# Transfers, part of the scaling and the residual's parts moved in a two-layer decoder: first rows of maxima, the change of layers, and three probability slots in the second layer

## The chip, the cores and the metric

One Trainium2 chip. The same program runs on its 8 cores, each on its own sequence (8 sequences of 512 positions, width 512, float32). The metric is the device time in microseconds of the slowest core, and the median of the runs shown.

## What is computed

Per core: self attention with rotary embedding, then cross attention over a context, then a small feed-forward block, each followed by a residual and a layer norm. Cut to what matters:

```python
x = layernorm(x + attn(x, Wq,bq, Wk,bk, Wv,bv, W0,b0))    # rope on q and k, 16 heads of 32, softmax
x = layernorm(x + xattn(x, ctx, Wq, Wk, Wv, Wo))          # 16 heads of 32, softmax, no biases
s = x @ Win + bin; h = relu(s[...,None]*W1 + b1); g = (h*W2).sum(-1) + b2
x = layernorm(x + g @ Wout + bout)
```

## The kernel before

The kernel is written by hand for the five engines, with semaphores and no planner: each engine's block below is its program order. Every float32 operand of a dense product is split in a high part (fp32r) and a low part (value minus high), and a product is made of three (hi·hi, hi·lo, lo·hi). Such a split is one activation (`Identity`) on ScalarE and one subtraction on GpSimd or VectorE.

Heads lie in 16 slots (`s` or `slot`), four to a group `g`. Scores need contraction over 96 rows (three parts of 32), so keys and queries are copied by DMA from their tiles into `k_stack` and `q_stack`: `stack_first_keys`, `stack_queries`, `stack_first_queries`, `stack_keys`, three DMAs of 128 KB for every two slots. All DMAs are issued by SyncE (SP), in program order, and each `wait_ge` there holds back all that is queued behind it. Two more rows of the stacks, 96 and 97, carry ones on the side of the keys and the negated row maxima on that of the queries, so that a score comes out with its maximum subtracted.

An attention layer runs like this:

- The lead: TensorE makes plain scores for slots 0 to 5 (`max_scores`, L1243) into two PSUM pairs `X`, VectorE reduces them (`reduce`, L926), and after slot 3 the group's maxima are transposed (`turn_max`, L1255), negated and split (`negate`, L936, L937) and written by `max_rows` (L340) into rows 96 and 97 of `q_stack`. Value products fill TensorE between them.
- `attention`: 16 steps `n` = 4·g + kt (`KT` = 4 blocks of keys). A step makes four scores (L1360) into the two banks `G`; ScalarE exponentiates each into a slot of probabilities (`p_tile`, L701); TensorE multiplies the step before by the values (`weighted`, L1269). Group g's first step waits for that group's `max_rows`. Maxima for later slots run six steps ahead.
- The softmax sums: GpSimd adds the first two steps of a group (L502) and, for 4, 3, 2 of the heads of groups 0, 1, 2, the third (L514); VectorE adds the third for the rest (L973) and the fourth of group 2 (L983); TensorE sums over partitions with a matrix of ones (`sums`, `sum_rest`, L1285), one step into the next group. VectorE takes the sums and inverts them (L948 to L954), GpSimd scales groups 0 and 1 (`scale_out`, L486), ScalarE makes the high part (`round_out`, L664), VectorE the low part (`low_out`). `copy_out` (L654) frees the accumulator of outputs: it may overwrite `o_raw` only after the scaling of the group before has read it, and `weighted` of a new group waits for it.
- The slots of probabilities rotate over four tiles in both layers; in the second layer the fourth is `res`, which also holds the residual. So there `x_hi` (`residual_high`, L811) and `x_lo` (L584) must both be taken from `res` before step 3.

The places that the change touches, in order of time: (1) SP's issue order from about 16 us on, up to `max_rows(SELF, 1)`: first keys and queries, then ones (L367) and bias rows (L370), `a_bo` (L371), the 1 MB load of `a_wo` into `acc` (L375), more keys and queries, `b_v` (L378), and `max_rows`; (2) the scaling of group 0 on GpSimd, ahead of the third additions of group 1, and `round_out(layer, 0)` on ScalarE in step 8; (3) `turn_max` of group 3 in step 10; (4) between the layers: key units `unit(CROSS, 0..3)`, the output rows with their norm (`output`, `ln_scalars`, `normalised`), their transposition (`turn`, `round_turned`, `low_turned`), the value products, the query units 4 to 7, SP's stacking, and the 1 MB load of `c_wo` (`load_raw("o1")`); (5) the second layer's slots and the residual's parts.

Of the kernel before, what the change touches and what calls it, by code (L numbers as in the profile page):

```python
# [14 lines left out]
H = 16  # L15
# [41 lines left out]
def dve_heads(g):  # L57

    return NC - pool_heads(g) if g < NGRP - 1 else 0

# [58 lines left out]
def decoder(nc, d):  # L119
    with ExitStack() as ctx:  # L120
# [147 lines left out]
        def p_tile(layer, n):  # L268

            if layer == SELF:  # L270
                return (res, prob[:, 2], prob[:, 0], prob[:, 1])[n % 4]
            return (prob[:, 2], prob[:, 0], prob[:, 1], res)[n % 4]
# [7 lines left out]
        def _(sp):  # L280
# [74 lines left out]
            for t in range(KT):  # L355
                if t:
# [3 lines left out]
            load_raw("v0", d["a_wv"])  # L360

# [4 lines left out]
            sp.wait_ge(const_ready, 8)  # L366
            sp.dma_start(k_stack[96:98, :, :].bitcast(F32),  # L367
                         inv_sum[0:2, :].unsqueeze(1).broadcast_to([2, H, S])).then_inc(ones_rows, 16)
            sp.wait_ge(zeros_ready, 1)
            sp.dma_start(bias_ones[98:100, :].bitcast(F32), inv_sum[0:2, 0:P]).then_inc(ones_rows, 16)  # L370
            sp.dma_start(o_raw[0:1, :], d["a_bo"]).then_inc(bo_in, 16)  # L371

# [5 lines left out]
            sp.dma_start(b_v[:, :], d["a_bv"]).then_inc(b_v_in, 16)  # L378
# [3 lines left out]
            stack_first_keys(SELF, 1, range(1, NC))  # L382
            sp.wait_ge(bo_hi, 1)
# [3 lines left out]
            stack_queries(SELF, 1, range(1, 2))  # L387
# [13 lines left out]
            sp.dma_start(acc[:, :, :], d["c_wq"]).then_inc(q1_raw_in, 16)  # L401
            stack_first_keys(CROSS, 0)
            load_raw("o1", d["c_wo"])
# [30 lines left out]
        def _(pool):  # L434
# [53 lines left out]
            def attention(layer, between):  # L488

                for g in range(NGRP):  # L490
# [16 lines left out]
                    if 0 < g <= POOL_SCALES:  # L507
                        scale_out(layer, g - 1)
                        if g == ALL_ADDED:
                            pool.wait_ge(o_scaled, q)  # L510
                    for c in range(pool_heads(g)):
                        pool.wait_ge(g_evac, GI["score", layer, KT * g + 2, c] + 1)
                        pool.wait_ge(acc_added, acc_count(q, 1, c))
                        pool.tensor_tensor(acc[:, c], acc[:, c], p_tile(layer, KT * g + 2)[:, c],  # L514
                                           ALU.add).then_inc(acc_added, 1)
                        if g == ALL_ADDED:
                            pool.wait_ge(acc_added, acc_count(q, 2, c))
                    between(g)
# [55 lines left out]
            ln_scalars(SELF, (2,))  # L574
            low_queries(1, 2)
            ln_scalars(SELF, (3,))
            low_queries(2, KT)
# [4 lines left out]
            for t in range(QT):  # L582
                pool.wait_ge(res_hi, t + 1)
                pool.tensor_tensor(x_lo[:, t], res[:, t], x_hi[:, t], ALU.subtract).then_inc(res_lo, 1)  # L584

            attention(CROSS, lambda g: None)
# [10 lines left out]
        def _(act):  # L597
# [68 lines left out]
            def attention(layer, between):  # L666
                for n in range(STEPS):
                    g, kt = divmod(n, KT)
                    for c in range(NC):
# [5 lines left out]
                        if layer == CROSS and n == 3 and c == 0:  # L675

                            act.wait_ge(res_lo, QT)
# [7 lines left out]
                        if n >= 4:  # L685

                            g3, kt3 = divmod(n - 4, KT)
                            q3 = NGRP * layer + g3
                            if g3 == ALL_ADDED and kt3 == KT - 1:
                                if c == 0:  # L690
                                    act.wait_ge(o_full, q3 + 1)
                                act.wait_ge(acc_full, NC * layer + c + 1)
                            elif c == 0:
                                act.wait_ge(p_used, used_count(layer, n - 4))
                            if kt3 < 2:
                                act.wait_ge(acc_added, acc_count(q3, 1, c))
                            elif kt3 == 2 and c < pool_heads(g3):
                                act.wait_ge(acc_added, acc_count(q3, 2, c))
                            elif kt3 == 2:
                                act.wait_ge(acc_finished, dve_count(q3, c))  # L700
# [3 lines left out]
                        if n == 2 * KT and c == 1:  # L704
# [90 lines left out]
            round_turned(CROSS, 0, o_hi)  # L795
            normalised(SELF, 3)
            for t in range(1, QT):
                round_turned(CROSS, t, o_hi)
            unit(CROSS, 3)
# [9 lines left out]
            def residual_high(t):  # L809

                act.activation(x_hi[:, t], res[:, t], ACT.Identity).then_inc(res_hi, 1)  # L811

            residual_high(0)
            residual_high(1)

            def between_cross(n):
                if n == 0:
                    residual_high(2)
                    residual_high(3)
# [48 lines left out]
        def _(dve):  # L868
# [241 lines left out]
            for t in range(QT):  # L1110
                output(SELF, t)
            low_cross(1)
            low_cross(2)
            for t in range(QT):
                low_turned(CROSS, t, o_hi, o_lo)
            low_cross(3)
# [51 lines left out]
        def _(pe):  # L1168
# [182 lines left out]
            def attention(layer):  # L1351
                for n in range(STEPS):
# [24 lines left out]
                    for j in range(2):  # L1377
                        if s < H and (n or j):
                            max_scores(layer, s, j)
                        for a in range(1, NGRP):  # L1380
                            if j == 0 and turn_step(a) == n:
                                turn_max(layer, a)
                    for t, group in FILL.get(n, ()):
# [3 lines left out]
                        if group and layer == CROSS:  # L1387
                            add_residual(t)
                for t in range(QT - layer):
# [33 lines left out]
            for t in range(QT):  # L1423
                turn(CROSS, t)
            weights_ready("v1")
            value_products(CROSS, 0, 3 * KT)
# [130 lines left out]
```

## Time and profile before

| | us |
|---|---|
| median of 3 runs (269.21 to 271.48) | 270.62 |
| the profiled execution | 270.46 |
| its span on the slowest core, 4 | 268.7 |
| spans of cores 0, 1, 2, 3 | 263.6, 261.0, 265.5, 262.9 |
| spans of cores 5, 6, 7 | 263.7, 260.1, 265.6 |
| TensorE busy on core 4 | 242.8 (90%) |
| VectorE, ScalarE, GpSimd busy | 185.3, 146.3, 144.7 |

The execution's time lies 1.8 us above the span of its slowest core. A busy TensorE is not one at its peak: matmuls are pipelined, and the clock that it was granted was at half speed in some stretches. Rows of a timeline give the start, the busy time, the engine, the line of the kernel, the operation, its tiles and, in brackets, how long the engine was idle before it and what ended that.

### The profile page before, as it was taken

What the parts mean: (1) busy time and instruction counts of PE and PEld (TensorE: products, weight loads), DVE (VectorE), ACT (ScalarE), POOL (GpSimd) and SP (SyncE); (2) the same over time, 40 slices, a digit from 0 to 9 for tenths busy, and PEclk for the clock granted to TensorE, in tenths of its full rate; (3) what the DMA queues carried; (4) which work ended last, traced back from release to release, by engine and by line L of the source; (5) the groups of instructions that cost most, each with busy time, mean ns of one, the idle gap of its engine ahead of it and who ended that gap; (6) DMA issues with size and microseconds to landing.
All of it is one profiled execution on the core that took longest, in us unless ns stands there. A gap on an engine that the chain in (4) does not pass through costs nothing.

```text
span 268.7 us, 3566 instructions; the slowest of 8 cores (260.1 to 268.7 us)
## 1 busy us (share of the span) xinstructions
PE 242.8 (90%) x1184; PEld 147.8 (55%) x1184; DVE 185.3 (69%) x256; ACT 146.3 (54%) x270; POOL 144.7 (54%) x159
## 2 busy tenths in 40 slices
PE   7989889679799989999999979989999899996981
PEld 7768667444234444345887758735445354564640
DVE  2579899844638979856785237957679788366952
ACT  3555720545448848662576315096577566716452
POOL 2199850709517999440185017269576784507522
PEclk9999999958889999999999979999999999999998
DMA  7996756972640030019008979382000000000004
GB/s 153 323 330 203 164 129 153 251 170 59 181 98 2 2 135 23 2 36 422 15 1 185 272 186 205 93 194 82 2 0 4 1 5 0 0 2 2 0 0 156
DMA packets 12122, 28.50 MB, mean 106 GB/s; under 512 B 4421, under 2 KB 4679, under 8 KB 11208
## 3 DMA queue, kind: packets, MB, share of 16 engines
q1 hardware_dynamic: 12104, 28.28, 39.0%
q8 instruction: 9, 0.15, 0.2%
q14 instruction: 9, 0.07, 0.1%
HBM read 14.44 MB, written 1.05 MB: 58 GB/s over the span
## 4 chain that ended last, share of the span: by engine, by line
PE 49%; DVE 12%; POOL 11%; issue 9%; SPq 6%; ACT 6%; DMA 5%; POOLq 0%; DVEq 0%; ACTq 0%
PE g L1203 9%; PE g L1360 9%; PE o_acc L1269 6%; PE x L1322 6%; PE x L1243 5%; PE s_acc L1285 5%; PE g L1223 4%; POOL acc L514 3%; POOL acc L502 3%; DMA q_stack<-neg_rows 3%; DVE acc L983 2%; DMA prob<-xT 2%; SPq L309 2%; SPq L324 2%; ACT res L714 1%
## 5 line engine op out<-in xcount | busy, mean ns | idle before, releaser
L926 DVE TENSOR_REDUCE neg_max<-x 128x2 f32<-128x1024 f32 x64 | 75.7, 1215 | 30.4 <-PE x L1243 30.3
L701 ACT ACTIVATE prob<-g 128x512 f32<-128x512 f32 x96 | 52.1, 597 | 28.1 <-PE g L1360 27.7
L1360 PE MATMUL g<-q_stack,k_stack 98*128 98x512 f32 x128 | 48.0, 449 | 6.8 <-DMA q_stack<-neg_rows 5.9
L1360 PEld LDWEIGHTS g<-q_stack,k_stack 98*128 98x128 f32 x128 | 22.3, 193 | 42.7 <-ACT prob L701 19.0
L1243 PE MATMUL x<-k_stack,q_stack 96*128 96x512 f32 x128 | 39.4, 410 | 2.9 <-issue 1.8
L1243 PEld LDWEIGHTS x<-k_stack,q_stack 96*128 96x128 f32 x128 | 23.8, 193 | 10.4 <-issue 3.7
L502 POOL TENSOR_TENSOR acc<-res,prob 128x512 f32<-128x512 f32 x16 | 21.5, 1367 | 10.2 <-ACT prob L701 6.3
L1269 PE MATMUL o_acc<-prob,values 128*32 128x512 f32 x192 | 26.4, 623 | 0.2
L701 ACT ACTIVATE res<-g 128x512 f32<-128x512 f32 x32 | 17.4, 595 | 16.4 <-PE g L1360 16.3
L502 POOL TENSOR_TENSOR acc<-prob 128x512 f32<-128x512 f32 x16 | 21.5, 1370 | 8.6 <-PE s_acc L1285 8.5
L514 POOL TENSOR_TENSOR acc<-acc,prob 128x512 f32<-128x512 f32 x18 | 25.8, 1457 | 0.3
L528 POOL TENSOR_TENSOR ln<-bn_mv,eps 128x1 f32<-128x1 f32 x12 | 2.7, 228 | 36.9 <-DVE bn_mv L1017 36.7
L452 POOL TENSOR_TENSOR w_lo<-raw,w_hi 128x512 fp32r<-128x512 f32 x12 | 15.2, 1285 | 11.0 <-ACT w_hi L601 10.9
L1203 PE MATMUL g<-x_hi,w_hi 128*128 128x512 f32 x48 | 19.1, 398 | 1.1 <-ACT values L627 0.8
L1203 PE MATMUL g<-x_hi,w_lo 128*128 128x512 f32 x48 | 18.7, 390 | 0.0
L1203 PE MATMUL g<-x_lo,w_hi 128*128 128x512 f32 x48 | 18.7, 390 | 0.0
L1223 PE MATMUL g<-w_hi,x_hi 128*128 128x512 f32 x32 | 13.0, 405 | 0.8 <-POOL w_lo L452 0.8
L1322 PE MATMUL x<-w_hi,o_hi 128*128 128x512 f32 x32 | 13.1, 411 | 0.0
L1223 PE MATMUL g<-w_hi,x_lo 128*128 128x512 f32 x32 | 12.6, 394 | 0.0
L1223 PE MATMUL g<-w_lo,x_hi 128*128 128x512 f32 x32 | 12.6, 393 | 0.0
L1322 PE MATMUL x<-w_hi,o_lo 128*128 128x512 f32 x32 | 12.6, 392 | 0.0
L1322 PE MATMUL x<-w_lo,o_hi 128*128 128x512 f32 x32 | 12.5, 392 | 0.0
(176 smaller groups left out, 448.2 us busy)
## 6 DMA issues: line engine op xcount, KB each, us to landing
k_stack<-prob SPq DMA_DIRECT2D x42, 128.0 KB, 3.2
q_stack<-o_hi SPq DMA_DIRECT2D x16, 128.0 KB, 4.0
q_stack<-acc SPq DMA_DIRECT2D x14, 128.0 KB, 2.3
prob<-xT SPq DMA_DIRECT2D x4, 256.0 KB, 5.9
prob<-a_wq SPq DMA_DIRECT2D x4, 256.0 KB, 8.9
acc<-rotary SPq DMA_DIRECT2D x2, 512.0 KB, 8.0
res<-rotary SPq DMA_DIRECT2D x2, 512.0 KB, 11.0
raw<-a_wv SPq DMA_DIRECT2D x1, 1024.0 KB, 8.4
```

The lines of the kernel that those rows point to most:

```text
L452: pool.tensor_tensor(w_lo[SLOT[name]][:, k], raw[:, k], w_hi[SLOT[name]][:, k], ALU.subtract).then_inc(raw_lo, 1)
L502: pool.tensor_tensor(acc[:, c], p_tile(layer, KT * g)[:, c], p_tile(layer, KT * g + 1)[:, c], ALU.add).then_inc(acc_added, 1)
L514: pool.tensor_tensor(acc[:, c], acc[:, c], p_tile(layer, KT * g + 2)[:, c], ALU.add).then_inc(acc_added, 1)
L701: act.activation(p_tile(layer, n)[:, c], G[i % NG][:, :], ACT.Exp, scale=SCALE).then_inc(g_evac, 1)
L926: dve.reduce_max(neg_max[:, a % 2, col:col + 2], X[n % NX][:, :].rearrange("p (t k) -> p t k", t=2), AX.X, negate=True).then_inc(x_done, 1)
L1203: one = pe.matmul(out[:, :], w[:, k, ms], x[:, k, :], start=m == 0, stop=m == 3 * KT - 1)
L1223: one = pe.matmul(out[:, :], x[:, k, ts], w[:, k, :], start=n == 0, stop=n == 3 * KT - 1)
L1243: last = pe.matmul(out[:, 512 * t:512 * t + 512], q_stack[0:96, s, q0:q0 + P], k_stack[0:96, s, :], start=True, stop=True)
L1269: last = pe.matmul(O_ACC[32 * c:32 * c + 32, :], values[:, kt, HD * h:HD * h + HD], p_tile(layer, n)[:, c], start=kt == 0, stop=kt == KT - ...
L1285: last = pe.matmul(S_ACC[32 * c:32 * c + 32, :], ones[:, :], src[:, c], start=start, stop=stop, tile_position=(0, 32 * c))
L1322: last = pe.matmul(out, o[:, g, ts], w[:, g, :], start=g == 0 and n == 0, stop=g == NGRP - 1 and n == 2)
L1360: pe.matmul(g_bank(("score", layer, n, c))[:, :], k_stack[0:98, slot, P * kt:P * kt + P], q_stack[0:98, slot, :], start=True, stop=True).t ...
```

## The change

It does the following.

- SP, first layer: `a_bo`, `b_v`, the ones rows and the bias rows are issued right behind the load of `a_wv`, ahead of the first stacked keys. The queries of slots 10 and 11 go ahead of the two rows of the output bias, whose semaphores SP waits for.
- Both layers: GpSimd scales group 0 behind the third additions of group 1 instead of ahead of them; ScalarE makes its high part after the third exponential of step 8, not the second. `turn_max` of group 3 comes behind the output products that fill step 10.
- Between the layers: the load of `c_wo` is issued ahead of the first stacked keys. ScalarE evacuates key unit 3 ahead of the norm of rows 3 and rounds all transposed rows behind that. VectorE makes the low part of unit 1 ahead of output rows 3, and those of units 2 and 3 ahead of the transposed rows. GpSimd takes the norm's scalars of rows 2 and 3 together. TensorE makes half of the first value tile ahead of the last transposition.
- Second layer: three slots of probabilities, without `res`; `x_hi` is taken one tile after each of the first four steps, `x_lo` two tiles after each of the first two groups' additions; the wait for `res_lo` ahead of step 3 is gone.

```diff
+def depth(layer):
+    return 4 if layer == SELF else 3
...
-            return (prob[:, 2], prob[:, 0], prob[:, 1], res)[n % 4]
+            return (prob[:, 2], prob[:, 0], prob[:, 1])[n % 3]
...
@@ sync
             load_raw("v0", d["a_wv"])
-            stack_first_keys(SELF, 0, range(2))
-            stack_queries(SELF, 0, range(2))
-            stack_first_keys(SELF, 0, (2,))
-            stack_queries(SELF, 0, (2,))
+            sp.dma_start(o_raw[0:1, :], d["a_bo"]).then_inc(bo_in, 16)
+            sp.dma_start(b_v[:, :], d["a_bv"]).then_inc(b_v_in, 16)
             sp.wait_ge(const_ready, 8)
             sp.dma_start(k_stack[96:98, :, :].bitcast(F32),
                          inv_sum[0:2, :].unsqueeze(1).broadcast_to([2, H, S])).then_inc(ones_rows, 16)
             sp.wait_ge(zeros_ready, 1)
             sp.dma_start(bias_ones[98:100, :].bitcast(F32), inv_sum[0:2, 0:P]).then_inc(ones_rows, 16)
-            sp.dma_start(o_raw[0:1, :], d["a_bo"]).then_inc(bo_in, 16)
-
+            stack_first_keys(SELF, 0, range(2))
+            stack_queries(SELF, 0, range(2))
+            stack_first_keys(SELF, 0, (2,))
+            stack_queries(SELF, 0, (2,))
...
             stack_queries(SELF, 0, range(FIRST, NC))
-            sp.dma_start(b_v[:, :], d["a_bv"]).then_inc(b_v_in, 16)
...
             stack_first_keys(SELF, 1, range(1, NC))
+            stack_queries(SELF, 1, range(1, 2))
             sp.wait_ge(bo_hi, 1)
...
-            stack_queries(SELF, 1, range(1, 2))
             max_rows(SELF, 1)
...
             sp.dma_start(acc[:, :, :], d["c_wq"]).then_inc(q1_raw_in, 16)
+            load_raw("o1", d["c_wo"])
             stack_first_keys(CROSS, 0)
-            load_raw("o1", d["c_wo"])
@@ gpsimd
-                    if 0 < g <= POOL_SCALES:
+                    if g == ALL_ADDED:
                         scale_out(layer, g - 1)
...
+                    if g == 1:
+                        scale_out(layer, 0)
                     between(g)
...
-            ln_scalars(SELF, (2,))
-            low_queries(1, 2)
-            ln_scalars(SELF, (3,))
-            low_queries(2, KT)
+            ln_scalars(SELF, (2, 3))
+            low_queries(1, KT)
...
-            for t in range(QT):
-                pool.wait_ge(res_hi, t + 1)
-                pool.tensor_tensor(x_lo[:, t], res[:, t], x_hi[:, t], ALU.subtract).then_inc(res_lo, 1)
-
-            attention(CROSS, lambda g: None)
+            def between_cross(g):
+                if g < 2:
+                    for t in (2 * g, 2 * g + 1):
+                        pool.wait_ge(res_hi, t + 1)
+                        pool.tensor_tensor(x_lo[:, t], res[:, t], x_hi[:, t], ALU.subtract).then_inc(res_lo, 1)
+
+            attention(CROSS, between_cross)
@@ scalar
-                        if layer == CROSS and n == 3 and c == 0:
-                            act.wait_ge(res_lo, QT)
...
-                        if n >= 4:
-                            g3, kt3 = divmod(n - 4, KT)
+                        if n >= depth(layer):
+                            g3, kt3 = divmod(n - depth(layer), KT)
...
-                                act.wait_ge(p_used, used_count(layer, n - 4))
+                                act.wait_ge(p_used, used_count(layer, n - depth(layer)))
...
-                        if n == 2 * KT and c == 1:
+                        if n == 2 * KT and c == 2:
                             round_out(layer, 0)
...
             unit(CROSS, 2)
             normalised(SELF, 2)
-            round_turned(CROSS, 0, o_hi)
+            unit(CROSS, 3)
             normalised(SELF, 3)
-            for t in range(1, QT):
+            for t in range(QT):
                 round_turned(CROSS, t, o_hi)
-            unit(CROSS, 3)
...
-            residual_high(0)
-            residual_high(1)
             def between_cross(n):
-                if n == 0:
-                    residual_high(2)
-                    residual_high(3)
+                if n < QT:
+                    act.activation(x_hi[:, n], res[:, n], ACT.Identity).then_inc(res_hi, 1)
@@ vector
             low_cross(0)
-            for t in range(QT):
+            for t in range(QT - 1):
                 output(SELF, t)
             low_cross(1)
+            output(SELF, QT - 1)
             low_cross(2)
+            low_cross(3)
             for t in range(QT):
                 low_turned(CROSS, t, o_hi, o_lo)
-            low_cross(3)
@@ tensor
-                            if j == 0 and turn_step(a) == n:
+                            if s < H and j == 0 and turn_step(a) == n:
                                 turn_max(layer, a)
...
+                    if n == turn_step(NGRP - 1):
+                        turn_max(layer, NGRP - 1)
...
-            for t in range(QT):
+            for t in range(QT - 1):
                 turn(CROSS, t)
             weights_ready("v1")
-            value_products(CROSS, 0, 3 * KT)
+            value_products(CROSS, 0, 6)
+            turn(CROSS, QT - 1)
+            value_products(CROSS, 6, 3 * KT)
```

## Rows read from the trace of the kernel before

**Rows 1.** The cores: span and mean granted TensorE clock

```profile
core 4: 268.7 us, clock 0.971
...
core 6: 260.1 us, clock 0.991
```

**Rows 2.** Timeline of TensorE, core 4, end of the first lead

```profile
55.53 1.19 PE L1360 MATMUL g<-q_stack,k_stack 98*128 98x512 f32 x2 [4.08 <-DMA q_stack<-neg_rows]
```

**Rows 3.** Timeline of TensorE, core 6: the same place, and between the layers

```profile
51.82 0.49 PE L1360 MATMUL g<-q_stack,k_stack 98*128 98x512 f32 x1 [0.35 <-ACT values L643]
...
133.55 0.66 PE L1334 MATMUL x<-ident,res 128*128 128x128 f32 x4 [0.67 <-ACT res L714]
...
147.78 1.16 PE L1243 MATMUL x<-k_stack,q_stack 96*128 96x512 f32 x4 [2.65 <-issue]
```

**Rows 4.** Timeline of SP, core 4, in front of the first maxima

```profile
37.83 1.79 SPq L371 DMA_DIRECT2D o_raw<-a_bo  x1
...
50.31 1.23 SPq L340 DMA_DIRECT2D q_stack<-neg_rows  x2
```

**Rows 5.** Timelines of TensorE and VectorE, core 4: first maximum made, first reduced

```profile
33.01 0.70 PE L1243 MATMUL x<-k_stack,q_stack 96*128 96x512 f32 x2 [1.07 <-DMA q_stack<-o_lo]
...
36.39 1.22 DVE L926 TENSOR_REDUCE neg_max<-x 128x2 f32<-128x1024 f32 x1
```

**Rows 6.** Windows, core 4: busy PE PEld DVE ACT POOL, PEclk, DMA share, GB/s

```profile
39.00:40.00 1.00, 1.00 (x6) 0.81 (x5) 0.91 (x2) 0.00 (x0) 0.00 (x0) 1.00 0.12 25
...
55.00:62.00 7.00, 6.47 (x19) 3.29 (x19) 2.45 (x2) 3.26 (x6) 1.51 (x2) 0.51 0.72 165
```

**Rows 7.** Timelines of SP and TensorE, core 5: maxima's rows issued, first score

```profile
47.73 1.19 SPq L340 DMA_DIRECT2D q_stack<-neg_rows  x2
...
52.88 0.97 PE L1360 MATMUL g<-q_stack,k_stack 98*128 98x512 f32 x2 [2.11 <-issue]
```

**Rows 8.** Timelines of GpSimd, ScalarE, TensorE, core 6, steps 6 to 9

```profile
73.79 5.00 POOL L502 TENSOR_TENSOR acc<-res,prob 128x512 f32<-128x512 f32 x4
79.10 1.29 POOL L486 TENSOR_TENSOR inv_sum<-o_raw,inv_sum 128x512 f32<-128x512 f32 x1 [0.30 <-DVE inv_sum L954]
80.34 4.67 POOL L514 TENSOR_TENSOR acc<-acc,prob 128x512 f32<-128x512 f32 x3
...
80.42 0.72 ACT L664 ACTIVATE o_hi<-inv_sum,b_v 128x512 fp32r<-128x512 f32 x1 [0.17 <-POOL inv_sum L486]
81.69 1.09 ACT L701 ACTIVATE res<-g 128x512 f32<-128x512 f32 x2 [0.54 <-PE g L1360]
82.66 0.60 ACT L654 ACTIVATE o_raw<-o_acc 128x512 f32<-128x512 f32 x1
...
85.07 1.06 PE L1285 MATMUL s_acc<-acc,ones 128*32 128x512 f32 x8 [0.60 <-POOL acc L514]
```

**Rows 9.** Timeline of SP, core 6, between the layers

```profile
131.24 5.62 SPq L309 DMA_DIRECT2D k_stack<-prob  x9
...
136.96 0.53 SPq L290 DMA_DIRECT2D raw<-c_wo  x1
...
141.64 1.31 SPq L333 DMA_DIRECT2D q_stack<-acc  x2
```

**Rows 10.** Windows, core 6, behind the wait between the layers

```profile
149.00:153.00 4.00, 4.00 (x12) 3.17 (x11) 1.87 (x2) 0.00 (x0) 0.00 (x0) 0.57 0.93 208
```

**Rows 11.** Timelines of TensorE, GpSimd, ScalarE, core 4, second layer

```profile
177.01 0.99 PE L1360 MATMUL g<-q_stack,k_stack 98*128 98x512 f32 x2 [0.76 <-ACT prob L701]
...
209.49 1.07 PE L1285 MATMUL s_acc<-acc,ones 128*32 128x512 f32 x8 [0.59 <-POOL acc L514]
...
214.84 0.27 PE L1255 MATMUL s_acc<-ident,neg_max 128*16 128x128 f32 x1 [0.51 <-DVE inv_sum L948]
...
195.12 5.01 POOL L502 TENSOR_TENSOR acc<-prob 128x512 f32<-128x512 f32 x4 [3.44 <-PE s_acc L1285]
...
206.12 1.08 ACT L701 ACTIVATE prob<-g 128x512 f32<-128x512 f32 x2 [0.65 <-PE g L1360]
```

More of the change, by code:

```diff
@@ L807, in _ @@
             act.activation(ident_r[:, :], ident[:, :], ACT.Identity).then_inc(ident_ready, 1)
-            def residual_high(t):
-                act.activation(x_hi[:, t], res[:, t], ACT.Identity).then_inc(res_hi, 1)
-            residual_high(0)
-            residual_high(1)
             def between_cross(n):
-                if n == 0:
-                    residual_high(2)
-                    residual_high(3)
+                if n < QT:
+                    act.activation(x_hi[:, n], res[:, n], ACT.Identity).then_inc(res_hi, 1)
                 if n in (13, 14):
```

## The prediction

> **What bounds the kernel now.** I began with the spans of all cores, since the metric is the slowest: core 4 takes 268.7 us, core 6 only 260.1, at a higher granted clock [rows 1]. The work is the same, so 8.6 us of the time is waiting that not every core has. The timeline of TensorE shows where it begins. Core 4 stands still for 4.08 us ahead of its first score with subtracted maxima, until the DMA of the maxima's rows lands [rows 2]. Core 6 waits there for 0.35 us, and for ScalarE [rows 3]. Behind such a wait the granted clock is at its lower level, 1.2 GHz: on core 4 its mean is 0.51 of full speed over 7 us [rows 6], which costs a TensorE that sets the pace 7 x 0.49 = 3.4 us. 4.08 + 3.4 is most of the 8.6. So core 4 is core 6 with a DMA wait on top, and I make the sum on core 6.
>
> Core 6 has one large wait left: 2.65 us between the layers ahead of the first plain scores, whose queries SP had begun to issue at 141.64 [rows 3, 9], with a mean clock of 0.57 over the 4 us that follow it, 1.7 us more [rows 10]. Elsewhere TensorE has gaps of 0.5 to 0.8 us only. It is the bound, so what counts is what ends its gaps.
>
> **First part: SP ahead of the first maxima.** On core 4 SP reaches the rows of the maxima at 50.31 [rows 4]. Four DMAs leave its path in front of them: 1.79 for the output bias [rows 4], and three more at some 0.6 each (two rows of maxima take 1.23), 3.6 us in all. They go where SP otherwise waits for the first keys, so they cost nothing there. VectorE had these maxima ready near 47.7, the time at which cores 5 and 6 issue, so SP gains 2.6 of the 3.6. More is gained in the DMA engines. The ones rows are written to two partitions, and while this runs the DMA share is 0.12, two engines of sixteen, at 25 GB/s [rows 6]; the 1 MB load of a_wo stands behind it. With it gone that load and all stacked keys and queries start some 3 us earlier. This matters because an early issue alone isn't enough: core 5 issues its rows at 47.73 and still waits 2.11 us, until 52.88 [rows 7], behind full queues. TensorE needs the rows at 51.5. Lower bound of the gain on core 4: 2.6 us of issue. Upper bound: everything by which it exceeds core 6, 8.6. I take all but 1.2 us of it, as the queue ahead of the rows is drained 3 us sooner on every core and core 5 lacked 2.1.
>
> The cost could be at the first plain maxima: the two-partition transfer now stands ahead of the first keys on its two engines. TensorE already waits 1.07 us for queries at 33.01, but VectorE reduces its first maximum at 36.39, after the rotary work [rows 5]. There are 3.4 us of cover; I cost it at nothing, at most 1 us. The Trainium skill ("DMA: Bandwidth & Descriptors", section "Why a DMA increments its semaphore by 16 and not by 1") says that the slowest dimension sets how many engines a transfer uses, the lowest-numbered ones; by that rule two lanes of every following key transfer come late, and if the cover failed the sum would be up to 1 us longer. The queries of slots 10 and 11 ahead of the bias rows: the same DMAs in front of the second rows of maxima, nothing; the bias rows come three issues later and are used in step 13.
>
> **Second part: group 0's scaling behind the third additions.** This one has a gain and, in the first layer, a larger cost. Before, TensorE waits 0.60 us for the third additions of group 1 at 85.07 [rows 8]. With the scaling (1.29) out of their way they start at 73.79 + 5.00 = 78.8 and end, at 4.67, near 83.5, not 85.0. But then comes the scaling, to 84.8. ScalarE, which did the second exponential of step 8 and found the scaled tile at once (0.17 idle), now comes to it after the third, at 82.2, and waits to 84.8. Queued behind it are the high part (0.67), the fourth exponential (0.54) and the copy of the accumulator (0.55) [rows 8]: 86.5. TensorE's weighted product waits for that copy and was at 83.4; it takes 1.0, and the sums, at 85.07 before, start at 87.5. That is 2.4 us later, with TensorE idle for 3 us in one piece. Gaps of 2.65 and 4.08 were both followed by the lower clock, so I add the 1.7 of [rows 10]. VectorE's low part and its maxima wait too and move with TensorE. Bounds: nothing (if the additions came earlier) to 5 us. I take 4.1, on every core.
>
> The additions take 1.56 us each in that row, and 1.25 in the group of four ahead of it [rows 8]. By the Trainium skill ("SBUF — State Buffer", section "Who interferes with whom") a VectorE instruction with two SBUF inputs and a GpSimd instruction that reads SBUF lock each other out; with VectorE held up at its low part, fewer such pairs would meet, the three would take 3.8 to 4.2, and this term would be 0.5 to 0.9 smaller.
>
> In the second layer there is no such cost. GpSimd starts the first additions of group 1 at 195.12, as there is no splitting of weights in front, and is through at 200.1; the thirds end at 204.8, the scaling at 206.1. ScalarE's third exponential of step 8 is at 206.12 [rows 11]. What is left is the gain, 0.59 at 209.49 [rows 11].
>
> **Third part: the last turn behind output products.** TensorE idles 0.51 us ahead of it, for VectorE's reading of the sums [rows 11]; three products (0.7 us) now cover that. 0.5 per layer, 1.0. The maxima's rows come 0.7 later and are needed two steps on.
>
> **Fourth part: between the layers.** The value products fill the 0.67 us in which TensorE waited for the last norm [rows 3]. ScalarE does key unit 3 (1.1) ahead of that norm but has lost one rounding, and GpSimd has one subtraction (1.3) less in front of the norm's scalars, while VectorE's rows 3 come 0.7 later; these cancel, and the query units start 0.6 earlier. The low part of unit 1 is ready some 2.6 us sooner, ahead of output rows 3, so SP's nine keys (5.62) run from 128.6 to 134.2, and the six behind them end near 138, without the 1 MB load between (its issue 0.53, its six followers 4.02 for an ordinary 3.7) [rows 9]. That load is issued once c_wv is split, near 120, in a stretch without transfers. So queues are empty when the first queries are issued, near 141.0. Before, they landed 147.78 - 141.64 = 6.1 us after SP began [rows 3, 9]; three issues and an unhindered landing take about 3.7 (issues 1.9, and 1.8 left). They land near 144.7, and TensorE is through at 144.4. Gain: 2.3 of the 2.65, and the clock's 1.7; bounds 0 and 2.65 + 1.7. With 0.67: 4.7.
>
> **Fifth part: three slots.** ScalarE loses two roundings in front of the first exponential, which is what TensorE's 0.76 us at 177.01 waits for [rows 11]: 0.7 gained. It now rounds 0.6 us in each of four steps of about 3 us with 2.2 us of exponentials, hidden. GpSimd has four subtractions of some 1.25 between the groups: 5.0 + 5.0 + 2.5 = 12.5 in group 0, and 5.0 + 4.7 + 1.3 + 2.5 = 13.5 in group 1, in a period of 15.4 (195.12 to 209.49 + 1.06) [rows 8, 11]. Hidden, with 2 us to spare. The residual's parts are used in step 13.
>
> **Sum on core 6.** 260.1 + 2.4 + 1.7 - 1.0 - 0.6 - 4.7 - 0.7 = 257.2. Other cores: 1.2 more for the slowest, 258.4. Around the span lie 1.8 us (270.46 against 268.7): **260.2**. The profiled execution is within 0.2 of the median of 270.62, so this is the forecast for the median.
>
> **The rivals.**
> - *The first layer's block does not come.* If ScalarE doesn't have to wait for the scaling, 4.1 goes, and 0.6 is gained as in the second layer: 255.5. For: additions may be faster. Against: they would have to end 2.5 us sooner.
> - *A DMA wait stays.* The rows of maxima, or the first queries, land late on one core all the same, as on core 5, which issued in time. 2.1 + 1.7 = 3.8: 264.0. For: landing times vary from core to core. Against: 3 us of queue are taken away.
> - *Slower: GpSimd sets the pace with three slots.* The exponentials of steps 4g+3 and 4g+5 now wait for additions one step earlier. It decides if GpSimd's additions run over their period of 15.4, by more than the spare 2 us, for instance by subtractions that meet VectorE's additions. Then each of three groups stalls as the first layer's step 8 does, 4.1: 260.2 + 12.3 = 272.5.
> - *Nothing gained.* The waits are made by something that the order doesn't touch, the slowest core keeps both, and the rest cancels with step 8: 269 to 271.
>
> **How the numbers follow.** Forecast 0.50, block absent 0.18, DMA wait stays 0.24, nothing gained 0.05, slower 0.03. The range reaches from the second case, 255.5, to the third with 1 us of spread, 265.0. No change means within 1%, 267.9 to 273.3, about what a measurement can tell here. Faster 0.92, same 0.05, slower 0.03.
>
> **What the profile after would show.** Right: spans of all cores within 2 us; no wait over 0.5 us for the rows of maxima; TensorE idle for 3 us in step 9 of the first layer, ScalarE's high part behind an idle of over 2 us on GpSimd, a lower clock behind it; the first plain scores of the second layer with under 0.8 us of idle and the full clock; no gap at the last turns. Wrong: a score that waits for the maxima's rows with SP early; sums of group 1 in the first layer still at 0.6; exponentials in the second layer that wait for GpSimd. What would make the prediction wrong above all is the size of step 8's block, since all else is read from gaps that exist.

## The result, and the profile after

The changed kernel takes 263.23 us, the median of four runs, against 270.41 for the kernel before in the same call. The ratio is 0.974, with a 95% interval of 0.969 to 0.979: faster by 2.6%. One of the four runs (276.6 us), and one of the four of experiment 4 (278.36 us), had cores at a clock below 0.95 that the other runs don't have; both are in the medians and stay out of the ratios. The profiled execution took 262.68 us, and its slowest core is now core 7, not core 4.

The spans and clocks of the cores, after, to be read beside [rows 1]:

```profile
core 0: 256.5 us, clock 0.984
...
core 4: 257.6 us, clock 0.984
...
core 6: 257.2 us, clock 0.986
core 7: 260.9 us, clock 0.984
```

Core 4 gained 11.1 us and core 6 gained 2.9. Core 6 ends exactly where the sum had put it, at 257.2, but core 7 ends 3.7 us behind it, where the forecast had allowed 1.2. From the fastest core to the slowest it is 4.4 us (256.5 to 260.9), not the 2 us that the prediction named as a sign of being right.

**The first rows of maxima.** TensorE on core 4, then SP on core 4, after, in answer to [rows 2] and [rows 4]:

```profile
51.52 0.94 PE L1357 MATMUL g<-q_stack,k_stack 98*128 98x512 f32 x2 [0.24 <-issue]
...
47.53 1.15 SPq L345 DMA_DIRECT2D q_stack<-neg_rows  x2
```

SP issues the rows 2.8 us earlier, and the 4.08 us of idle time are 0.24. No core waits over 0.6 us there.

**Steps 6 to 9 of the first layer.** GpSimd, ScalarE, VectorE and TensorE on core 6, after, in answer to [rows 8]:

```profile
74.08 5.01 POOL L506 TENSOR_TENSOR acc<-res,prob 128x512 f32<-128x512 f32 x4
79.06 3.76 POOL L518 TENSOR_TENSOR acc<-acc,prob 128x512 f32<-128x512 f32 x3
82.79 1.26 POOL L490 TENSOR_TENSOR inv_sum<-o_raw,inv_sum 128x512 f32<-128x512 f32 x1
84.02 2.50 POOL L456 TENSOR_TENSOR w_lo<-raw,w_hi 128x512 fp32r<-128x512 f32 x2
...
84.08 0.72 ACT L671 ACTIVATE o_hi<-inv_sum,b_v 128x512 fp32r<-128x512 f32 x1 [1.60 <-POOL inv_sum L490]
84.71 0.58 ACT L705 ACTIVATE res<-g 128x512 f32<-128x512 f32 x1
...
81.38 5.68 DVE L969 TENSOR_TENSOR acc<-acc,prob 128x512 f32<-128x512 f32 x1
...
85.34 0.49 PE L1357 MATMUL g<-q_stack,k_stack 98*128 98x512 f32 x1 [2.10 <-ACT res L705]
85.92 1.82 PE L1266 MATMUL o_acc<-res,values 128*32 128x512 f32 x8
87.44 2.01 PE L1282 MATMUL s_acc<-acc,ones 128*32 128x512 f32 x8
```

Read it from the end: TensorE's score waited 2.10 us for the fourth exponential of step 8, that one stood behind the high part (L671) on ScalarE's queue, and that one waited for GpSimd's scaling (L490), which is now behind the thirds. A window of the same core, from 86 us on (columns as in [rows 6]), shows the lower clock behind it, and one of core 7 the lower clock behind another wait, told next:

```profile
86.00:90.00 4.00, 4.00 (x19) 1.06 (x19) 3.99 (x4) 0.79 (x3) 0.92 (x2) 0.57 0.52 184
...
75.00:79.00 4.00, 4.00 (x15) 1.47 (x15) 2.98 (x3) 1.84 (x5) 3.24 (x3) 0.57 0.00 0
```

**The new limit of the slowest cores.** Core 7 loses its time earlier. ScalarE and TensorE on core 7, after:

```profile
72.37 0.63 ACT L608 ACTIVATE w_hi<-raw 128x512 fp32r<-128x512 f32 x1 [3.65 <-DMA raw<-c_wk]
...
73.54 0.98 PE L1357 MATMUL g<-q_stack,k_stack 98*128 98x512 f32 x2 [2.75 <-ACT prob L705]
...
88.26 0.50 PE L1357 MATMUL g<-q_stack,k_stack 98*128 98x512 f32 x1 [0.77 <-ACT res L705]
```

ScalarE wants the second layer's key weights for its first high part in step 4, and the exponentials are queued behind that. Cores 1, 3 and 5 idle there for 2.08, 2.35 and 1.08 us; cores 0, 2, 4 and 6 don't. In step 8, the cores that had waited longest (1, 3, 7) lose only 0.77. The list of DMA issues (KB each, median us from issue to landing) of core 6, and then of core 7:

```profile
raw<-c_wk SPq DMA_DIRECT2D x1, 1024.0 KB, 6.4
...
raw<-c_wk SPq DMA_DIRECT2D x1, 1024.0 KB, 9.4
```

Core 7 is 2.9 us behind core 6 at the score of step 4 (73.54 against 70.62), 4.5 some 5 us later, and 3.0 between the layers (142.74 against 139.72), since core 6 has its own wait in step 8. Another 0.7 comes in the last norm, where core 7's clock is 0.86 and 0.71 from 236 to 244 us and core 6's is 1.00.

This wait was there before the change, smaller. ScalarE on core 5, before:

```profile
72.36 0.63 ACT L601 ACTIVATE w_hi<-raw 128x512 fp32r<-128x512 f32 x1 [1.99 <-DMA raw<-c_wk]
```

TensorE idled 1.09 us behind it on that core, and less than 0.8 for that cause on every other.

**Between the layers.** TensorE, SP and GpSimd on core 6, after, in answer to [rows 3] and [rows 9]:

```profile
139.72 0.47 PE L1200 MATMUL g<-o_hi,w_hi 128*128 128x512 f32 x1 [0.58 <-POOL w_lo L575]
147.99 1.09 PE L1240 MATMUL x<-k_stack,q_stack 96*128 96x512 f32 x4
...
122.68 0.33 SPq L295 DMA_DIRECT2D raw<-c_wo  x1
131.97 9.41 SPq L314 DMA_DIRECT2D k_stack<-prob  x15
144.66 1.14 SPq L338 DMA_DIRECT2D q_stack<-acc  x2
...
135.00 4.23 POOL L575 TENSOR_TENSOR w_lo<-acc,w_hi 128x512 fp32r<-128x512 f32 x3
```

The first maximum has no idle time ahead of it, and the clock of core 6 is 1.00 there. In its place is a small wait that the forecast didn't have: the query weights' low parts come in a row of three behind the norm's scalars of rows 3, and the first query unit waits 0.58 us for them (1.05 and 1.08 on cores 5 and 7).

**The second layer.** TensorE on core 6, before and after (L1360 and L1285 are lines of the kernel before, L1357 and L1282 the same ones after), then VectorE and GpSimd, after, in answer to [rows 11]:

```profile
168.44 0.99 PE L1360 MATMUL g<-q_stack,k_stack 98*128 98x512 f32 x2 [0.76 <-ACT prob L701]
...
215.69 1.07 PE L1285 MATMUL s_acc<-acc,ones 128*32 128x512 f32 x8 [0.20 <-DVE acc L983]
...
166.07 0.98 PE L1357 MATMUL g<-q_stack,k_stack 98*128 98x512 f32 x2
...
212.71 1.06 PE L1282 MATMUL s_acc<-acc,ones 128*32 128x512 f32 x8 [0.79 <-DVE acc L979]
...
207.52 1.53 DVE L987 TENSOR_TENSOR o_lo<-inv_sum,o_hi 128x512 fp32r<-128x512 f32 x1
208.98 3.58 DVE L979 TENSOR_TENSOR acc<-acc,prob 128x512 f32<-128x512 f32 x4
...
183.83 5.01 POOL L506 TENSOR_TENSOR acc<-prob 128x512 f32<-128x512 f32 x4 [0.36 <-PE s_acc L1282]
...
193.78 2.52 POOL L591 TENSOR_TENSOR x_lo<-res,x_hi 128x512 fp32r<-128x512 f32 x2
```

The waits for the third additions, for the last turn and ahead of the first exponentials are gone. Three slots hold nothing up: GpSimd's 12.6 us of work (5.01, thirds 3.76, scaling 1.27, 2.52) in group 1 fit the period. But the sums of group 2 wait 0.79 us (0.77 to 0.84 on every core) for VectorE's fourth additions, where before they waited 0.20.

### The profile page after: what moved, and what is told of

It is laid out like the page before. It is cut to its first block, busy times and chain, and to the rows that moved or that the text cites. A ratio compares the mean times of both kernels' runs of the same rounds, so it can differ in the third digit from the quotient of the medians.

```text
span 260.9 us, 3569 instructions; the slowest of 8 cores (256.5 to 260.9 us)
## 1 busy us (share of the span) xinstructions
PE 239.3 (92%) x1184; PEld 146.7 (56%) x1184; DVE 187.2 (72%) x256; ACT 146.8 (56%) x270; POOL 142.8 (55%) x159
## 3 DMA queue, kind: packets, MB, share of 16 engines
HBM read 14.44 MB, written 1.05 MB: 59 GB/s over the span
## 4 chain that ended last, share of the span: by engine, by line
PE 49%; DVE 14%; POOL 12%; DMA 10%; issue 7%; ACT 5%; SPq 1%; POOLq 0%; DVEq 0%; ACTq 0%
PE x L1240 9%; PE g L1357 8%; PE g L1220 7%; PE g L1200 6%; PE o_acc L1266 6%; DMA raw<-c_wv 4%; DMA raw<-c_wk 4%; PE x L1319 3%; PE s_acc L1282 3%; POOL acc L506 3%; DVE acc L979 2%; DMA prob<-xT 2%; POOL w_lo L456 2%; DVE acc L969 2%; POOL w_lo L575 2%
## 5 line engine op out<-in xcount | busy, mean ns | idle before, releaser
L705 ACT ACTIVATE prob<-g 128x512 f32<-128x512 f32 x112 | 60.9, 596 | 31.3 <-PE g L1357 30.8
L1357 PE MATMUL g<-q_stack,k_stack 98*128 98x512 f32 x128 | 47.9, 443 | 4.9 <-ACT prob L705 3.1
L1357 PEld LDWEIGHTS g<-q_stack,k_stack 98*128 98x128 f32 x128 | 22.1, 190 | 40.9 <-ACT prob L705 24.7
L1266 PE MATMUL o_acc<-prob,values 128*32 128x512 f32 x224 | 30.7, 620 | 0.2
L1240 PEld LDWEIGHTS x<-k_stack,q_stack 96*128 96x128 f32 x128 | 23.0, 189 | 9.3 <-DVE neg_max L922 2.9
L518 POOL TENSOR_TENSOR acc<-acc,prob 128x512 f32<-128x512 f32 x18 | 24.0, 1356 | 0.3
L650 ACT ACTIVATE values<-g 128x512 f32<-128x512 f32 x8 | 4.8, 594 | 16.6 <-PE g L1220 16.6
L608 ACT ACTIVATE w_hi<-raw 128x512 fp32r<-128x512 f32 x16 | 9.2, 626 | 7.0 <-DMA raw<-c_wk 3.6
L1220 PE MATMUL g<-w_hi,x_lo 128*128 128x512 f32 x32 | 12.6, 394 | 0.0
L1220 PE MATMUL g<-w_lo,x_hi 128*128 128x512 f32 x32 | 12.6, 394 | 0.0
L1319 PE MATMUL x<-w_lo,o_hi 128*128 128x512 f32 x32 | 12.6, 392 | 0.0
```

The source lines that it names most:

```text
L608: act.activation(dst[:, k], raw[:, k], ACT.Identity).then_inc(raw_hi, 1)
L705: act.activation(p_tile(layer, n)[:, c], G[i % NG][:, :], ACT.Exp, scale=SCALE).then_inc(g_evac, 1)
L1220: one = pe.matmul(out[:, :], x[:, k, ts], w[:, k, :], start=n == 0, stop=n == 3 * KT - 1)
L1240: last = pe.matmul(out[:, 512 * t:512 * t + 512], q_stack[0:96, s, q0:q0 + P], k_stack[0:96, s, :], start=True, stop=True)
L1266: last = pe.matmul(O_ACC[32 * c:32 * c + 32, :], values[:, kt, HD * h:HD * h + HD], p_tile(layer, n)[:, c], start=kt == 0, stop=kt == KT - ...
L1319: last = pe.matmul(out, o[:, g, ts], w[:, g, :], start=g == 0 and n == 0, stop=g == NGRP - 1 and n == 2)
```

## The experiments

Four kernels ran on one chip, where the kernel before took 268.65 us (median of 17 runs). Ratios are against that. The changed kernel itself wasn't run on this chip, so between it and an experiment I compare the two ratios, and the spans in the profiled executions. The ranges in the expectations start from the other measurement, where the kernel before took 270.4; a ratio times 270.4 is what can be held against them.

**1. SP's front alone, on the kernel before.**

```diff
+ sp.dma_start(o_raw[0:1, :], d["a_bo"]); sp.dma_start(b_v[:, :], d["a_bv"])
+ (ones rows and bias rows)
  stack_first_keys(SELF, 0, range(2)); stack_queries(SELF, 0, range(2)) ...
- (ones rows, bias rows, a_bo behind them; b_v later)
...
  (the queries of slots 10 and 11 ahead of the two rows of the output bias)
```

> The kernel before with nothing but SP's new order around the first rows of maxima. Theory (the first wait of the slowest core was a landing behind a badly placed row of maxima and nothing else): the waits of 4.08 us on core 4 and 2.11 us on core 5 are gone with the half clock behind them, no core waits over 0.7 us there, and what is left of the slowest core's excess is the landing of c_wk in steps 4 and 5 on the odd cores; 263 to 266 us against 270.4, which is the smaller part of what core 6 gained in the whole change but most of what the slowest core gained. Rival (the order alone doesn't do it; the landing itself is late): 268 to 270.5 us, and a wait over 2 us is still on one core near 50 us.

Measured: 267.00 us (8 runs), ratio 0.992 (0.990 to 0.995). No core idles 0.7 us or more near 52 us, so the order is the cause of that wait. But the time gained is only 0.8%, 2.1 us. The ratio makes 268.3 of the 270.4, outside the theory's 263 to 266 and within the rival's range, though the rival's wait is nowhere. The spans say why: they go from 257.2 on core 0 to 264.9 on core 3. TensorE on core 3, with two other waits:

```profile
72.88 0.99 PE L1360 MATMUL g<-q_stack,k_stack 98*128 98x512 f32 x2 [2.59 <-ACT prob L701]
...
151.20 2.05 PE L1243 MATMUL x<-k_stack,q_stack 96*128 96x512 f32 x4 [2.72 <-issue]
```

The larger wait for c_wk comes with SP's new front, not with anything later in the change. On cores 1, 3, 4 and 7 TensorE idles 1.57 to 2.59 us near 72, and these have the four longest spans (262.2 to 264.9); on the others it idles less than 0.7. The wait between the layers is still in this kernel, 2.03 to 2.94 us.

**2. The scaling back ahead of the thirds.**

```diff
-                    if g == ALL_ADDED:
+                    if 0 < g <= POOL_SCALES:
                         scale_out(layer, g - 1)
...
-                    if g == 1:
-                        scale_out(layer, 0)
...
-                        if n == 2 * KT and c == 2:
+                        if n == 2 * KT and c == 1:
                             round_out(layer, 0)
```

> The changed kernel with group 0's scaling ahead of the thirds again, in both layers, and ScalarE's rounding back one chunk. Theory (that order is what makes TensorE wait 2.0 us in step 8 of the first layer): the idle time of 2.0 us near 85 us and the half clock behind it go, a wait of some 0.6 us for the thirds comes back in each layer; cores 0, 2, 4 and 6 end 1.5 to 3 us earlier than in the changed kernel, and the time is 260 to 262 us against 263.2. Rival (the odd cores, which wait for c_wk before, set the time and are not held in step 8 at all): those cores' spans stay within 0.7 us, and the time stays at 262.5 to 263.5 us.

Measured: 261.12 us (4 runs, 261.03 to 261.28), ratio 0.970 (0.966 to 0.974). GpSimd, VectorE and TensorE on core 0:

```profile
78.81 1.28 POOL L490 TENSOR_TENSOR inv_sum<-o_raw,inv_sum 128x512 f32<-128x512 f32 x1 [0.24 <-DVE inv_sum L948]
80.05 4.66 POOL L518 TENSOR_TENSOR acc<-acc,prob 128x512 f32<-128x512 f32 x3
...
80.89 0.99 DVE L967 TENSOR_TENSOR acc<-acc,prob 128x512 f32<-128x512 f32 x1
...
84.77 1.06 PE L1280 MATMUL s_acc<-acc,ones 128*32 128x512 f32 x8 [0.58 <-POOL acc L518]
```

The idle time for the fourth exponential in step 8 is gone on every core, and 0.58 us for the thirds is back: the order of these two is the cause.

Cores 0 and 2, 256.5 in the changed kernel, took 254.4 and 254.0, a gain of 2.1 and 2.5 us, as the theory said. It had said the same of cores 4 and 6, and they took 258.2 each, 0.6 and 1.0 us longer than in the changed kernel, behind a wait for c_wk that they hadn't had there. Cores 1 and 3 gained 0.6 each, as the rival said: what they no longer lose in step 8 was small, since they wait for c_wk first. Cores 5 and 7 gained 2.6 and 5.1, more than the rival allows the odd cores. The time by ratio is 0.4% under that of the changed kernel, about 1.2 us (262.2 against 263.4 of 270.4, between the theory's range and the rival's); the two intervals overlap a little, so it is the spans of cores 0 and 2 that show the gain. A second thing is seen here. With step 8 out of the way, the cores fall in two classes: 254.0 to 255.8 without a wait of over 1 us for c_wk, 258.2 to 259.4 with one (cores 1, 3, 4, 6: 1.71 to 2.64 us). Which cores are in which class changes from kernel to kernel. The clock of core 3 behind it:

```profile
72.00:80.00 8.00, 7.56 (x22) 4.12 (x23) 2.98 (x3) 4.72 (x10) 6.29 (x6) 0.57 0.05 13
```

8 us at 0.57 would cost a TensorE that sets the pace 3.4 us. Against core 0, core 3 was 2.35 us behind at 72.44 and 5.18 at 79.10, so the clock cost 2.8, more than the wait itself (2.27).

**3. Everything between the layers as before.**

```diff
+ stack_first_keys(CROSS, 0)
  load_raw("o1", d["c_wo"])
- stack_first_keys(CROSS, 0)
...
- ln_scalars(SELF, (2, 3)); low_queries(1, KT)
+ ln_scalars(SELF, (2,)); low_queries(1, 2); ln_scalars(SELF, (3,)); low_queries(2, KT)
...
  (ScalarE, VectorE and TensorE in their old order too)
```

> The changed kernel with all that lies between the layers as before: c_wo behind the first fifteen key issues, GpSimd's scalars and low parts, ScalarE's and VectorE's order, all turns ahead of the value products. Theory (SP's place of c_wo is what cost the 2.65 us ahead of the first maximum): that wait is back at 2.0 to 2.7 us with a half clock of some 3 us behind it, while the 0.58 us wait of unit KT for its low parts is gone; 266 to 268 us against 263.2. Rival (this part's gain was cover found elsewhere, since the start of unit KT is later in any case): the wait comes back under 1.2 us and the time is within 1 us of the changed kernel, 262.5 to 264.2 us.

Measured: 268.69 us (10 runs), ratio 1.000 (0.996 to 1.004), which is 270.4 on the scale of the expectation. Without this part the change gains nothing that can be measured; with it 2.6%, or 7.0 us of 268.65. Both the theory's 266 to 268 and the rival's are under that; the wait is back, as the theory said, and larger than its 2.0 to 2.7 us. TensorE, then SP, then the landing of c_wo, on core 3:

```profile
153.68 2.05 PE L1242 MATMUL x<-k_stack,q_stack 96*128 96x512 f32 x4 [4.47 <-issue]
...
140.90 0.52 SPq L295 DMA_DIRECT2D raw<-c_wo  x1
...
146.47 1.90 SPq L338 DMA_DIRECT2D q_stack<-acc  x2
...
raw<-c_wo SPq DMA_DIRECT2D x1, 1024.0 KB, 9.0
```

A window of the same core:

```profile
153.00:157.00 4.00, 3.32 (x8) 2.68 (x9) 2.09 (x2) 0.00 (x0) 0.00 (x0) 0.50 1.01 234
```

The load of c_wo, issued at 140.90, lands 9.0 us later and is still under way when the queries are issued. The wait is 2.2 to 4.5 us depending on the core (4.07, 4.47 and 4.19 on 1, 3 and 5; in the kernel before it was 1.8 to 3.3), and the clock behind it is at 1.2 GHz. All the changes of order between the layers were put back at once, so that the place of c_wo is the cause of the wait is read from these rows; no run moved that load alone. On core 0 a wait of 2.31 us is followed by half clock in all windows from 150 to 156, at a busy TensorE. On core 0 of experiment 1 a wait of 2.12 us ahead of the same instruction (it ran at 146.38) is followed by none:

```profile
146.00:164.00 18.00, 17.62 (x75) 13.86 (x76) 14.10 (x14) 5.25 (x11) 7.08 (x6) 1.00 0.80 176
```

So the clock behind such a wait is no fixed price.

**4. ScalarE's high parts of c_wk one step later.** Meant to take the wait for c_wk away and to leave all else alone.

```diff
-                if 4 <= n < 4 + KT:
-                    split_tile("k1", n - 4)
+                if 5 <= n < 5 + KT:
+                    split_tile("k1", n - 5)
```

> The changed kernel with nothing but ScalarE's four k1 high parts one step later (steps 5 to 8 for 4 to 7), so that they are behind c_wk's landing. Theory (the wait of up to 3.65 us of ScalarE for c_wk starves TensorE in step 4 on the odd cores and is what the slowest core has over core 6): the idle time of 2.1 to 2.8 us near 73 us on cores 1, 3 and 7 goes; the step-8 wait, from which these cores were spared, comes to them instead at 2.0 us, so that all eight spans lie at 256 to 258.5 us and the time is 260 to 262 us. Rival (the two waits are the same slack seen twice, and GpSimd's k1 low parts, which follow the high ones, are now later too and hold the additions of group 1): the wait at step 8 grows over 3 us on the odd cores, and the time stays at 262.5 us or rises to 265.

Measured: 265.35 us (4 runs, three of them at 263.94 to 266.46), ratio 0.984 (0.977 to 0.990), against 0.974 for the changed kernel (the two intervals overlap by 0.002). By ratio that is 266.0: my theory's 260 to 262 fell. The rival's mechanism held, on all cores and not only on the odd ones, and the time is 1 us above its 265. GpSimd, ScalarE, VectorE and TensorE on core 3:

```profile
73.35 1.28 POOL L456 TENSOR_TENSOR w_lo<-raw,w_hi 128x512 fp32r<-128x512 f32 x1 [7.33 <-ACT w_hi L608]
...
77.69 5.01 POOL L506 TENSOR_TENSOR acc<-res,prob 128x512 f32<-128x512 f32 x4
...
87.63 0.72 ACT L671 ACTIVATE o_hi<-inv_sum,b_v 128x512 fp32r<-128x512 f32 x1 [4.83 <-POOL inv_sum L490]
...
82.81 6.57 DVE L969 TENSOR_TENSOR acc<-acc,prob 128x512 f32<-128x512 f32 x1 [1.02 <-ACT res L705]
...
88.89 0.80 PE L1357 MATMUL g<-q_stack,k_stack 98*128 98x512 f32 x1 [5.32 <-ACT res L705]
```

The wait near 73 us is gone on all eight cores, and all eight idle 5.28 to 5.34 us in step 8. Between c_wk and that block lies one more link, which I had left out of the prediction: GpSimd makes two low parts of c_wk ahead of group 1's additions. They wait for ScalarE's high parts, and the additions, thirds and scaling all come later. On core 6 GpSimd's idle time ahead of the first low part grew from 4.53 to 7.36 us, the additions began at 76.62 instead of 74.08, 2.5 us later, and TensorE's idle time grew from 2.10 to 5.30. (On core 7 of the changed kernel GpSimd idles 7.47 us there as well, but TensorE is late by then too and loses only 0.77 in step 8.) On cores 0, 1 and 4 a wait of 0.99 to 1.37 us for the second layer's rows of maxima near 182 comes on top. So no run took the wait for c_wk away without adding another: that it is what holds the slowest cores is read from the traces and the spans, not shown by a run.

**Not tried.** What follows from this, both halves of that splitting moved together (GpSimd's low parts behind group 1's additions), and this with the scaling put back, wasn't run, nor was the second layer with four slots, nor c_wo's place alone, nor the low parts of the query weights in their old order. Experiment 2 was the fastest kernel that ran.

## Why the prediction was right or wrong

- **Core 4's first wait: right.** It was to fall from 4.08 to little, and fell to 0.24 without a low clock behind it. Experiment 1 shows that the front alone does it. The cost at the first plain maxima was put at nothing: on core 4 TensorE waits 0.77 us for queries there, 1.07 before, and VectorE's first reduction starts at 36.22, 36.39 before.
- **"Other cores: 1.2 more for the slowest": wrong, and this is the step that failed.** It measured 3.7 (260.9 against 257.2). These 2.5 us more are most of the 3.0 by which the median of 263.2 lies above 260.2; the other 0.5 is the median against the profiled execution's 262.68. It is the step in which I took as gain "all but 1.2 us" of the 8.6 by which core 4 exceeded core 6, that is 7.4. The front alone gave 2.1 (experiment 1). That the whole still gained 7.2 of the 10.4 forecast is luck in part: the change of layers gave the slowest core more than I had counted. I had summed up the other cores' differences in one allowance and had asked of each only about the rows of maxima. The wait that took over is c_wk's landing in step 4. In kind and price it is the rival "a DMA wait stays" (3.8 us, 264.0), at a place that the rival didn't name; 263.2 is nearer to its 264.0 than to 260.2. The wait could be read from the trace of the kernel before (1.99 us of ScalarE on core 5), and so could this: late cores issued c_wk late, between 62.59 and 68.61, the two cores of a pair 1.7 to 3.8 us apart, and it landed in 6.6 to 7.5 us. After, every core issues it between 61.67 and 62.98, and on four of the eight it takes 7.7 to 9.4. That the nearness of the issues makes it so isn't shown.
- **Step 8 of the first layer: right in mechanism, too large in size.** The sums were to start at 87.5 and started at 87.44, but 0.3 of that was there ahead of the step, TensorE idles 2.1 us where 3 were worked out, and the eight weighted products took 1.82 us at the lower clock, which I had counted behind them. The clock was 0.57 over 4 us, as assumed, but it did not cost another 1.7. Core 2 idles 2.00 us at the same place with the clock at 1.00 behind it; it was 0.3 us ahead of core 6 before the step (70.32 against 70.62) and 0.7 ahead after it (89.72 against 90.46), so the low clock cost core 6 some 0.4: core 2, at full clock, has to wait 0.40 for VectorE's maxima at 89.72. The whole step cost core 6 3.1 us, not 4.1: from the score at 70.33 to the maximum at 87.09 it took 16.8 us before, and from 70.62 to 90.46 19.8 after. The thirds took 3.76, not the 4.67 that I used, and at the lower end of the 3.8 to 4.2 that went with the rule of the Trainium skill ("SBUF — State Buffer", section "Who interferes with whom"). By that rule, a VectorE instruction with two SBUF inputs and a GpSimd instruction that reads SBUF exclude each other; the trace agrees: VectorE's one addition at 81.38 took 5.68 us and ended 0.5 us after GpSimd's unbroken run of instructions did, at 86.5. In experiment 2 it was the other way round: the same addition at 80.89, inside an unbroken run too, took 0.99, and GpSimd's thirds 4.66 instead of 3.76. What decides which engine waits isn't shown.
- **Thirds in the second layer, last turns, three slots: the gaps are gone, the gain is not all there.** -0.6, -1.0 and -0.7 were read from gaps that are gone. But from the score at 166.07 to the sums at 212.71 core 6 gained 0.6 us, where 1.1 were counted (thirds 0.6 and one turn 0.5), as the next point tells. Experiments 1 and 3 bear out the sum of all that differs between them: step 8's 4.1 less these three is 1.8, and the ratios are 0.8% (2.1 us) apart, a loose check, since the waits for c_wk differ between these two runs as well.
- **A new 0.79 us: missed.** I had not asked what is late next in the second layer. It is VectorE's fourth additions, behind a low part of 1.53 us, and the trace of the kernel before had them ending last already, by 0.20 (the row at 215.69). The order of scaling and thirds is not the cause: experiment 2 has the old order and idles 0.85 there. On every core the wait is 0.77 to 0.87 in the four kernels with three slots and at most 0.20 in the two with four; no run changed the slots alone.
- **Between the layers: the wait went as forecast; for the slowest core the price was too small.** 4.7 was forecast; putting it all back costs 7.0 us. The wait that comes back is not the 2.65 of core 6 before but up to 4.5, and the half clock lasts up to 6 us. The 0.58 for the low parts of the query weights goes the other way. I had written that these changes in order cancel; they did not.
- **That core 6 ended at the forecast 257.2** is luck in part, and no proof of its terms: errors of both signs met. Set the same instruction of TensorE on core 6 before and after side by side. The first query product started at 136.81 and starts at 139.72, 2.9 us later, as the terms give (2.4 + 1.7 - 0.5 - 0.67), but in them step 8 is 1.0 too large, and against it stand the 0.3 that was there ahead of it, the 0.58 for the low parts, which I hadn't counted, and a rest of a few tenths. The score at 168.44 now starts at 166.07, 2.4 earlier, where the terms give 1.8; the sums at 215.69 start at 212.71, 3.0 earlier, where they give 2.9.
- **A reading of the prediction that was wrong:** core 6 had gaps of more than 0.5 to 0.8 us elsewhere, 1.02 at 36.69 and 1.12 at 252.70. The change doesn't touch them, and the sum didn't use them.

## What to carry to other kernels

When the worst wait of the slowest core is removed, ask on every core what that core will now wait for at the next load that its engines split or read, since cores that were late issued it late. The waits that took over here (c_wk, the fourth additions) stood in the trace of the kernel before, at 1.99 and 0.20 us: look for the small waits behind the large one. Ahead of a move, list what is queued in front of each instruction on all engines, splitting of later weights included; one step later on ScalarE cost TensorE 3.2 us by way of GpSimd's queue. The change of layers, with the large load moved to where the queues are otherwise empty, was the part that carried the gain.

## What the runs showed of the hardware

- **Of two cores with a 1 MB load at about the same point of the program, one gets it later.** In the five kernels with the new front the cores of each pair (0 and 1, 2 and 3, 4 and 5, 6 and 7) issue c_wk within 1.7 us of each other, 12 of the 20 within 0.4, and the one gets it up to 3.1 us faster: 6.4 and 9.4 in the rows above. These times count from each core's own first instruction; how far apart the two cores of a pair began isn't in the rows. In all 20 pairs of these five traces the slower landing took 7.7 us or more, and in 16 it was on the core that issued later. Before, with issues further apart, none took over 7.5. While the load runs, core 6 moves 344 GB/s in one window of 2 us and core 7 250:

```profile
66.00:68.00 2.00, 2.00 (x14) 1.24 (x7) 0.27 (x2) 0.95 (x2) 0.00 (x0) 1.00 0.99 344
...
66.00:68.00 2.00, 2.00 (x14) 1.16 (x7) 0.28 (x2) 0.85 (x2) 0.00 (x0) 1.00 0.92 250
```

  The Trainium skill ("HBM Reference", section "Specifications (TRN2)") has the two cores of a domain share about 716 GB/s, some 358 each when both stream. 344 and 250 (all that the cores' DMA engines moved in the window) add up to 594, so by that figure neither would be short. What the two cores share here stays open; no run set them apart on purpose.
- **A VectorE addition of 0.99 us took 5.68 and 6.57 us** (the changed kernel, core 6, and experiment 4, core 3), each ending some 0.5 us after GpSimd's unbroken run. In experiment 2 GpSimd lost instead, 4.66 us for thirds of 3.76.
- **A wait of 2.31 us was followed by 6 us at half clock, and one of 2.12 us, ahead of the same instruction in another kernel, by none** (experiments 3 and 1). In step 8 of the changed kernel 2.10 us on core 6 were followed by 0.57 over 4 us, 2.00 on core 2 by 1.00.
- **What the low clock costs depends on what else waits**: 1.6 us on core 7 from 73.54 to 78.35 against core 6 (2.92 behind, then 4.51), 0.4 on core 6 in step 8 against core 2.
